# Cross attention: the mask of the probability scores moved from matmuls to a GpSimd selection on the exponentials

**Trace summary.** How to read it: one execution, slowest core, us unless ns; L and a number is a source line. 1 busy time by engine, 2 the same in 40 slices (tenths; PEclk the granted TensorE clock), 3 DMA queues, 4 the chain that set the end, 5 groups by cost and what they waited for, 6 DMA issues and landing times. The chain is left out here.

```text
span 3426.0 us, 103796 instructions
## 1 busy us (share of the span) xinstructions
PE 3103.2 (91%) x36960; PEld 2186.7 (64%) x36960; DVE 2329.9 (68%) x4110; ACT 1718.4 (50%) x3362; POOL 1414.8 (41%) x2196
## 2 busy tenths in 40 slices
PE   5999698989979999998899769999999999997998
PEld 4777355555546666665677547777777777775666
DVE  2666488888865555554455458888888888885565
ACT  2555455555531111110455447777777777776443
POOL 2444376767650000000234444444544444443665
PEclk9999799999989999999799979999999999999999
DMA  1000477777751000000000077777787877773111
GB/s 54 1 0 1 100 202 191 201 189 195 194 164 35 1 1 0 0 0 15 2 0 0 7 159 174 172 177 177 176 179 171 182 175 177 180 171 93 39 43 30
DMA packets 193977, 345.06 MB, mean 101 GB/s; under 512 B 35996, under 2 KB 149296, under 8 KB 186160
## 3 DMA queue, kind: packets, MB, share of 16 engines
q1 hardware_dynamic: 193852, 343.47, 41.9%
HBM read 258.14 MB, written 78.51 MB: 98 GB/s over the span
## 5 line engine op out<-in xcount | busy, mean ns | idle before, releaser
L2501 DVE TENSOR_REDUCE cross_part_max<-cross_max_ps 100x2 f32<-100x960 f32 (+1 forms) x768 | 867.3, 1157 | 174.1 <-PE cross_max_ps L2403 90.6
L2312 ACT ACTIVATE cross_probs<-cross_prob_ps 124x400 f32<-124x400 f32 x1536 | 735.1, 503 | 253.7 <-PE cross_prob_ps L2418 226.1
L2418 PE MATMUL cross_prob_ps<-cross_query_op,cross_key_op 99*128 99x100 bf16 x6144 | 545.8, 209 | 9.1 <-issue 2.2
L2418 PEld LDWEIGHTS cross_prob_ps<-cross_query_op,cross_key_op 99*128 99x128 bf16 x6144 | 377.6, 97 | 217.8 <-ACT cross_probs L2312 103.6
L2399 PE MATMUL cross_max_ps<-cross_key_op,cross_query_op 96*100 96x480 bf16 (+1 forms) x1536 | 463.3, 374 | 2.3 <-DVE cross_part_max L2501 2.2
L2434 PE MATMUL cross_out_ps<-cross_probs,cross_values 120*32 120x100 f32 x12288 | 344.2, 252 | 15.0 <-ACT cross_out_t L2319 14.2
L821 ACT ACTIVATE moe_tanh_g<-moe_gate_ps 128x400 f32<-128x400 f32 x128 | 64.5, 504 | 505.9 <-PE moe_up_ps L871 505.9
L2434 PEld LDWEIGHTS cross_out_ps<-cross_probs,cross_values 120*32 120x32 f32 x12288 | 259.9, 110 | 47.7 <-issue 18.0
L602 DVE TENSOR_REDUCE attn_row_max<-attn_score_ps 100x8 f32<-100x800 f32 x128 | 127.1, 993 | 204.2 <-PE attn_score_ps L433 204.2
L1626 POOL TENSOR_TENSOR memory_parts<-memory_rest,memory_zeros 128x1464 bf16<-128x1464 f32 x64 | 169.2, 2643 | 208.4 <-DVE memory_rest L1855 208.4
L808 POOL TENSOR_TENSOR moe_rstd<-moe_var_eps,shared_minus_half 100x4 f32<-100x4 f32 x8 | 8.1, 1009 | 593.6 <-DVE moe_var_eps L1019 593.6
(11 more groups left out here) (250 smaller groups left out, 6213.2 us busy)
## 6 DMA issues: line engine op xcount, KB each, us to landing
key_parts<-memory_parts SPq DMA_DIRECT2D x576, 122.0 KB
cross_key_op<-key_parts SPq DMA_DIRECT2D x384, 183.0 KB, 2.9
cross_key_op<-key_parts SPq DMA_DIRECT2D x384, 122.0 KB, 2.8
memory_keys<-in_ctx SPq DMA_DIRECT2D x32, 1320.0 KB
cross_keys<-in_ctx SPq DMA_DIRECT2D x32, 1320.0 KB
cross_key_op<-key_parts SPq DMA_DIRECT2D x384, 61.0 KB, 2.8
memory_keys<-in_ctx SPq DMA_DIRECT2D x32, 124.0 KB
cross_keys<-in_ctx SPq DMA_DIRECT2D x32, 124.0 KB
```

Of the source, the lines that this page charges most:

```text
L2312: nc.scalar.activation(probs[:, (CHUNKS * g + c) % 2, i, :], prob_ps[0:LAST, i % 2, 0:FOUR_Q], ACT.Exp, scale=SCALE).then_inc(probs_ready, 1)
L2418: last = nc.tensor.matmul(target, key_op[g][:, c, i, n * TILE:n * TILE + FULL], query_op[:, FOUR * g + i, :], start=(t < TILES - 1), stop= ...
L2501: nc.vector.tensor_reduce(part_max[:, h:h + 2, c], max_ps[0:SEQ, 2 * pair:2 * pair + 2, 0:chunk_width(c)], AX.X, ALU.max).then_inc(max_tak ...
```

**Old kernel.**

- median of three runs: 3422.93 us (3418.48 to 3427.7)
- profiled execution, its own time: 3427.76 us
- its span: 3426.0 us
- TensorE matmul busy (PE), whole span: 3103.2 us, 91%
- VectorE (DVE): 2329.9 us, 68%
- ScalarE (ACT): 1718.4 us, 50%
- GpSimd (POOL): 1414.8 us, 41%
- in the stretch 2400 to 2500 us, inside cross attention: PE 98.31, DVE 84.82, ACT 75.78, POOL 49.65 of 100 us; granted clock 1.00

**Reference program.**

```python
def _mha(q, k, v):                       # q (32, 100, 256), k = v = ctx (32, 1444, 256)
    qh, kh, vh = (split into 16 heads of 16)
    scores = jnp.einsum('bhqd,bhkd->bhqk', qh, kh) / math.sqrt(hd)
    qi = jnp.arange(Sq)[:, None] + (Sk - Sq)
    ki = jnp.arange(Sk)[None, :]
    scores = jnp.where((ki <= qi)[None, None], scores, MASKED_BIAS)   # -10000
    attn = jax.nn.softmax(scores, axis=-1)
    out = jnp.einsum('bhqk,bhkd->bhqd', attn, vh)
```

**Change tried.** The mask matmul of the last tile is left out. In its place GpSimd sets the hidden exponentials of a group's last chunk to zero, in the four heads at once, and the matmuls that apply this chunk wait for it. GpSimd does so between the first and the second instruction of the split of the next group's negated maximum. In the first chunk of a group the third probability scores now stand ahead of the values matmuls of the chunk before.

```diff
@@ class Chain
+    def mark(self, instruction):
         self.n += 1
         instruction.then_inc(self.sem, 1)
+
+    def settle(self):
         self.engine.wait_ge(self.sem, self.origin + self.n)
+
+    def __call__(self, instruction):
+        self.mark(instruction)
+        self.settle()
@@ gpsimd
-                nc.gpsimd.tensor_scalar(hides_bf[:, :], hides[:, :], NEG, None, ALU.mult).then_inc(consts_ready, 1)
...
+                def mask_probs(r, g):
+
+                    view = probs[:, (CHUNKS * g + CHUNKS - 1) % 2, :, HIDES_AT // TILE * SEQ:FOUR_Q]
+                    nc.gpsimd.affine_select(out=view, in_=view, compare_op=ALU.is_ge, fill=0.0, base=REACH,
+                                            pattern=[[0, FOUR], [1, SEQ]], channel_multiplier=-1).then_inc(masked, 1)
+
+                def exponentials_done(r, g):
+                    pool.wait_ge(probs_ready, FOUR * (GROUP_CHUNKS * r + CHUNKS * (g + 1)))
+
+                def split_neg(r, g, mask_of=None):
+                    if mask_of:
+                        exponentials_done(*mask_of)
                     pool.wait_ge(neg_ready, GROUPS * r + g + 1)
...
-                    chain(plain(neg_parts[:, at, 0], neg_max[:, at]))
+                    chain.mark(plain(neg_parts[:, at, 0], neg_max[:, at]))
+                    if mask_of:
+                        mask_probs(*mask_of)
+                    chain.settle()
...
                     for g in range(GROUPS):
                         last_group = g == GROUPS - 1
+                        if g:
+                            mask_of = (b, g - 1)
+                        else:
+                            mask_of = (b - 1, GROUPS - 1) if not number(b) or b >= 1 else None
                         if not last_group or following:
-                            split_neg(b + 1 if last_group else b, (g + 1) % GROUPS)
+                            split_neg(b + 1 if last_group else b, (g + 1) % GROUPS, mask_of)
+                        else:
+                            exponentials_done(*mask_of)
+                            mask_probs(*mask_of)
...
+                exponentials_done(LAST_ROW, GROUPS - 1)
+                mask_probs(LAST_ROW, GROUPS - 1)
                 add_residual(LAST_ROW)
@@ tensor
                     for n in range(FOUR):
-                        t = FOUR * c + n
                         target = prob_ps[0:FULL, i % 2, n * SEQ:(n + 1) * SEQ]
-                        if t == TILES - 1:
-                            nc.tensor.matmul(target, ident_bf[0:LAST, 0:FULL], hides_bf[:, :], start=True, stop=False)
                         last = nc.tensor.matmul(target, key_op[g][:, c, i, n * TILE:n * TILE + FULL],
-                                                query_op[:, FOUR * g + i, :], start=(t < TILES - 1), stop=True)
+                                                query_op[:, FOUR * g + i, :], start=True, stop=True)
...
                     pe.wait_ge(probs_ready, FOUR * (k + 1))
+                    if c == CHUNKS - 1:
+                        pe.wait_ge(masked, GROUPS * r + g + 1)
...
                             scores_for_probs(b, g, c, 1)
-                            apply_before(b, g, c)
+                            if c:
+                                apply_before(b, g, c)
                             scores_for_probs(b, g, c, 2)
+                            if not c:
+                                apply_before(b, g, c)
                             if coming:
                                 scores_for_max(n, ng, c, 1)
```

More of the change, by code:

```diff
@@ L65, in begin @@
         self.origin, self.n = origin, 0
-    def __call__(self, instruction):
+    def mark(self, instruction):
         self.n += 1
         instruction.then_inc(self.sem, 1)
+    def settle(self):
         self.engine.wait_ge(self.sem, self.origin + self.n)
+    def __call__(self, instruction):
+        self.mark(instruction)
+        self.settle()
 def self_attention_pass(nc, prefix, x_tokens, x_dram, ident, minus_half, wq, bq, wk, bk, wv, bv, wo, bo, ln_g, ln_b):
@@ L2042, in cross_attention_pass @@
         hides = mem.sbuf("hides", [LAST, SEQ])
-        hides_bf = mem.sbuf("hides_bf", [LAST, SEQ], BF16)
         hides_q = mem.sbuf("hides_q", [SEQ, LAST], BF16)
@@ L2066, in cross_attention_pass @@
         neg_ready, neg_parts_ready = mem.sem("neg_ready"), mem.sem("neg_parts_ready")
-        arg_ready, hidden_ready = mem.sem("arg_ready"), mem.sem("hidden_ready")
+        arg_ready, hidden_ready, masked = mem.sem("arg_ready"), mem.sem("hidden_ready"), mem.sem("masked")
         prob_scores, probs_ready, applied = mem.sem("prob_scores"), mem.sem("probs_ready"), mem.sem("applied")
@@ L2071, in cross_attention_pass @@
         weighed, divided = mem.sem("weighed"), mem.sem("divided")
-        CONSTS = 5
+        CONSTS = 4
         SLOT = 16 * len(PART_RUNS)
@@ L2209, in add_residual @@
                     nc.gpsimd.tensor_tensor(out=attn[:, :], in0=attn[:, :], in1=x_res[:, :], op=ALU.add).then_inc(added, 1)
-                def split_neg(r, g):
+                def mask_probs(r, g):
[7 more added lines that the diff above has]
+                        exponentials_done(*mask_of)
                     pool.wait_ge(neg_ready, GROUPS * r + g + 1)
```

**Effect.** The edit cost 5.2% of the run time.

The changed kernel takes 3600.85 us (3597.09 to 3607.8, six runs) against 3424.17 us for the kernel before in the same runs: ratio 1.0521, 95% interval 1.0505 to 1.0538, so 177 us slower. Its profiled execution took 3602.79 us, with a span of 3601.1 us.

The account below looks back on a forecast made before the run. The prediction took cross attention to be bound by TensorE's instruction order, with its waits added to the time. It summed 128 x 1.4 = 179 us, less 26 for masks, less about 20 for stalls: +133 us, 3557 us, range 3495 to 3605.

Parts of the forecast that it names:

- Both gains that the sum took off: Cross attention, TensorE: 26 us for the removed mask matmuls and about 20 us for small ScalarE stalls, both subtracted.
- the prediction's main step: GpSimd's selection stands behind an instruction waiting for VectorE, so last-chunk values matmuls start late: 1.6 and 1.2 us per group.
- The delay of 1.4 us for each group: Next maxima matmuls on TensorE move 1.6 and 1.2 us later; taken as 128 x 1.4 = 179 us.
- The gain of at most 26 us from 512 mask matmuls: TensorE in cross attention: each removed 100-column mask matmul gives back at most 0.05 us, 512 x 0.05 = 26 us.
- The 20 us allowed for small stalls that vanish when TensorE is late: Small stalls on ScalarE were allowed to vanish when TensorE is late, taking about 20 us off.
- That the new order fills only part of the hole: TensorE, before the values matmuls: moving the third probability scores ahead fills only part of the wait; no size given.
- The way to the other side: Negated maxima ready early enough, or reordered scores cover the wait; only removed matmuls count: about 3400 us; faster, chance 0.05.
- the estimate of 0.45 to 0.5 us: GpSimd's selection of 124x400 elements, once per group, estimated at 0.45 to 0.5 us from 905 ns for 100x800.

**Why the prediction was right, and where its sizes were off.**

The prediction was 3557 us, range 3495 to 3605, slower with a chance of 0.92. The kernel takes 3601 us, 177 us more than before, where 133 were predicted. The direction is right, and the time is in the range, but only 4 us below its upper end. Both gains that the sum took off were too large, and its delay for each group was a little too small, so that every error lay on the same side.

**The main cause of the outcome** is where the selection stands in GpSimd's order. It stands behind an instruction that needs VectorE's negated maximum, so the values matmuls of each group's last chunk (the matmuls that apply its exponentials to the values) wait for VectorE, GpSimd's 0.21 us instruction and the selection in turn. This was the prediction's main step, and it holds. With the selection alone moved ahead of that wait the kernel took 3471 us instead of 3601, so the place costs 130 us of the 177. With the selection made at its place but not waited for it took 3455 us, so the whole wait costs 145 us. In the trace of the changed kernel the last exponential ends at 2512.57, the negated maximum at 2513.74, and the selection runs from 2514.02 to 2514.56.

**The rest** comes from the same steps: the new order of the third scores alone made the kernel before 56 us slower (3477 us), the masks left out made it 16 us faster (3405 us), and the selection done as early as it can be, in the new order, costs 3471 - 3455 = 16 us. In sequence: 3421, +56 the order (3477), -22 the masks gone and the selection run unawaited (3455), +16 the wait for an early selection (3471), +130 the wait behind the maximum (3601). These prices hold in the new order. In the old order the late place costs 3693 - 3452 = 241 us; of the 111 us more, I estimate that some 70 go with the lower clock of TensorE.

**The delay of 1.4 us for each group** was nearly right, in part by luck. The prediction added GpSimd's first instruction (0.21 us), the selection (0.5) and signalling (0.05) to GpSimd's start, and then 0.9 us for the values matmuls: 1.66 us to the next maxima matmuls. Measured, the values matmuls start 2514.71 - 2513.87 = 0.84 us after GpSimd does, not 0.76, as the selection takes 543 ns and not 450 to 500; and from their start to the next maxima matmuls it is 0.82 us, not 0.9, as the 0.9 is a listed duration and not the distance of two starts. The two errors cancel. From the start of VectorE's last maximum to the next maxima matmuls it went from 2.08 to 3.63, 2.35 to 3.64 and 2.08 to 3.52 us in three groups of a row: 1.55, 1.29 and 1.44 us more. In the fourth, with its extra wait of the third scores, it went from 2.61 to 4.11 us. Over 2100 to 3100 us the means are 2.28 and 3.76 us, so 1.48 us more a group.

**The gain of at most 26 us from 512 mask matmuls** was mis-sized: the sum took the bound itself, and without any mask the kernel gained 16 us. The distance of 0.05 us between the starts of two matmuls is what one costs where TensorE never waits. Part of the gain is lost again in waits: TensorE idles 7.3 us for ScalarE's exponentials ahead of the scores in the kernel without a mask, 1.6 us in the kernel before; the other 4 us are within the noise. The Trainium skill, "TensorE: Matmul & The Clock Gate", Wait — 56ns, not 53.3ns?, gives N / 2.4 GHz + 2.5 ns between starts at full clock, which I estimate at 44 ns for 100 columns or 23 us in all; the trace agrees on the distance (0.05 us), and the measured gain is again less.

**The 20 us allowed for small stalls that vanish when TensorE is late** did not show, and no row stood behind it. ScalarE's copy of the outputs still holds TensorE up for 0.5 us in each row, since it hangs on the very matmuls that are late: 14.2 us before and 15.3 us after over the whole pass. And TensorE now idles 32.5 us, about 1 us in each row, for the first exponential of a chunk, which the third scores need in their new place; before, this wait was 1.6 us. With the 26 and the 20 us set to 16 and 0, the prediction's sum is 128 x 1.4 - 16 = 163 us; with the measured 1.48 us for each group it is 173 us of the 177.

**That the new order fills only part of the hole** was right, but had no price. With the selection at its place the order is worth 92 us (3693 without it, 3601 with it), of which I estimate some 20 us for the order itself and 70 for TensorE's lower clock without it. With the selection early it costs 19 us (3452 without, 3471 with), and alone in the kernel before it costs 56 us. A term that changes its sign with its surroundings can't be added to a sum from one run.

**The way to the other side**, the negated maxima ready early or the wait covered, with 3400 us, did not come about. Its price was near: the kernel without any mask or wait takes 3405 us, 16 us under the kernel before, and no kernel tried here went below it. What stays open is whether an arrangement with GpSimd's selection could get below the kernel before: the best one tried, with the selection early and the old order of the scores, is 32 us above it.

**What to carry to other kernels.**

Before work is moved to an engine that is half idle, look at what that engine waits for just ahead of the place where the work is put: here GpSimd handed its wait for VectorE on to the selection behind it, and through that to TensorE. A few small matmuls on the busiest engine were worth 16 us here, and the hand-over that replaced them needed 47 us even when made as early as the data allowed. Where an instruction waits for two things in turn, the profile may name the first; compare the end of each with the start.

**What the runs showed of the hardware.**

- GpSimd's selection takes 905 ns for 100x800 elements and 543 ns for 124x400. Half the elements of a partition, 62% of all elements, take 60% of the time, so the estimate of 0.45 to 0.5 us was low.
- TensorE's granted clock fell behind holes of 1.5 to 1.9 us once in each group, though TensorE was busy for 84% of the time: in the kernel with the old order and the late selection it is 0.93 over 2100 to 3100 us. In one stretch of 4.2 us it was 0.59, and the stretch took 1.6 us longer than the same work at 1.00. A hole of 1.88 us in the same kernel was followed by a stretch at 1.00. With the holes of the changed kernel, 0.5 to 1.35 us, most batch rows ran at 1.00 and took 41.0 us, but two ran at 0.92 and took 43.9 and 43.7 us. So with the shorter holes the drop was rarer, but not gone; which holes lower the clock was not settled.
- A GpSimd selection on memory of its own, beside VectorE's maxima from PSUM, slowed nothing: 3455 us with it unawaited, where the new order and the missing masks add up to 3461. The Trainium skill, "GPSIMD Engine Reference", Specifications, says that the two share SBUF interfaces, with contention for VectorE instructions in a 2-port mode or with two SBUF inputs; VectorE's maxima have one input, in PSUM; the selection runs beside those of the 100x960 form, and their mean is 1154 ns with the unawaited selection and 1152 ns in the kernel before, which agrees.
